# Score banks read in pairs, one load on another queue, and new orders in a graph attention kernel

## The edit

- Eight PSUM tensors of one bank become four of two banks, `banks`; `bank[n]` is now a view of one half.
- All row maxima are taken by `row_maxima`, one instruction for the two banks of a pair, and all exponentials by `exps_of`.
- x of the second batch is loaded alone on ScalarE's queue; x of the third and fourth follows the value weights on SyncE's.
- `k_kept` becomes one semaphore for each batch.
- The orders of ScalarE, VectorE, TensorE and GpSimd and the bank tables are new. Of TensorE's fillers (`keep_busy`) some are moved or dropped. `prepare`, `scores_both(0, 0, 0, 1, 1, 1)` and `keep_values(3)` change sides of the branch. `weigh` is defined and not called.

```diff
+        banks = [ctx.enter_context(nc.psum_tensor(f"banks{n}", [128, 2, 512], F32)) for n in range(4)]
+        bank = [banks[n // 2][:, n % 2, :] for n in range(8)]
...
-                sp.dma_start(x_rest[:], a["x_t"].rearrange("d (b i) -> d b i", i=N)).then_inc(rest_in, 16)
                 sp.dma_start(wvb[:, 0:2], a["w_v"][:, 0:2]).then_inc(wv_in, 16)
+                sp.dma_start(x_rest[:, 1:B - 1, :], a["x_t"][:, N:].rearrange("d (b i) -> d b i", i=N)).then_inc(rest_in, 16)
...
+                nc.scalar.dma_start(x_rest[:, 0, :], a["x_t"][:, 0:N]).then_inc(second_x_in, 16)
                 exp_table()
...
+                def exps_of(b, c, pp):
+
+                    act.wait_ge(st_mm, 8 * b + 4 * c + 2 * pp + 2)
+                    if b > 0:
+                        act.wait_ge(pv_mm, QUADS * (b - 1) + 2 * c + pp + 1)
+                    both = slice(4 * c + 2 * pp, 4 * c + 2 * pp + 2)
+                    nc.scalar.activation(probs[:, both, :], banks[pp][:, :, :], ACT.Exp).then_inc(exp_done, 2)
...
+                def row_maxima(b, c, pp):
+
+                    dve.wait_ge(s_mm, SCORE_AT[b, c, 2 * pp + 1])
+                    nc.vector.tensor_reduce(neg_max[b][:, c, :, 2 * pp:2 * pp + 2].rearrange("p j u -> p u j"),
+                                            banks[pp][:, :, :].rearrange("p u (j i) -> p u j i", j=2), AX,
+                                            ALU.max, negate=True).then_inc(s_max, 2)
...
                 keep_busy(7)
-                make_qk(0)
-                keep_busy(2, 4)
-                pe.wait_ge(k_kept, 1)
-                make_qk(1)
+                make_qk(0); make_qk(1)
+                keep_busy(2, 0)
                 scores(0, 0)
-                pe.wait_ge(k_kept, 2)
+                pe.wait_ge(q_kept, 2)
                 make_qk(2)
...
                 pe.wait_ge(s_max, 20)
                 scores_both(1, 0, 0, 2, 1, 1)
-                keep_busy(5, 7)
+                keep_busy(4, 5)
                 pe.wait_ge(exp_done, 10)
```

More of the change, by code:

```diff
@@ L66 @@
 MAX_OF_BATCH = [max(SCORE_AT[b, c, p] for c in range(NC) for p in range(4)) for b in range(B)]
-Q_BANK, K_BANK, V_BANK = (7, 6, 5, 5), (6, 5, 7, 7), (6, 7, 6, 6)
-FLAG_BANK, PREP_BANK, TURN_MAX_BANK = 7, 5, (6, 7, 7, 6)
-SUM_BANK = (((7, 7), (7, 7), (0, 0), (7, 4)),
[3 rows of a table removed]
[L74 to L80, removed]
+Q_BANK, K_BANK, V_BANK = (7, 5, 5, 6), (6, 4, 7, 5), (6, 7, 7, 6)
+FLAG_BANK, PREP_BANK, TURN_MAX_BANK = 5, 6, (7, 6, 6, 6)
+SUM_BANK = (((6, 6), (6, 6), (1, 1), (4, 6)),
[3 rows of a table added]
+TURN_BANK = (((6, 6), (6, 6), (7, 7), (1, 4)),
+             ((7, 7), (3, 3), (3, 3), (4, 3)),
+             ((3, 3), (5, 5), (2, 2), (2, 4)))
+HID_BANK = (((6, 5), (6, 5), (7, 1), (1, 4)),
+            ((7, 4), (2, 7), (2, 7), (2, 3)))
+WH_BANK, FRONT_BANK = ((1, 6, 5, 4), (1, 7, 2, 3)), ((7, 3, 6, 3), (5, 2, 3, 5))
+BACK_BANK = ((5, 7, 3, 5),)
 MIX = 4
-MIX_OF = ((4, 4), (4, 4), (4, 4), (4, 0))
+MIX_OF = ((4, 4), (4, 4), (4, 4), (4, 3))
 FRONTS = ((1, 2, 3, 5), (1, 2, 3, 4))
@@ L171, in build @@
         adj_here, late_in = sems("adj_here", 2), sems("late_in", 2)
-        first_in, rest_in, wv_in, wv_more_in, rows_in, xtok_in = (sem(n) for n in (
-            "first_in", "rest_in", "wv_in", "wv_more_in", "rows_in", "xtok_in"))
+        first_in, second_x_in, rest_in, wv_in, wv_more_in, rows_in, xtok_in = (sem(n) for n in (
+            "first_in", "second_x_in", "rest_in", "wv_in", "wv_more_in", "rows_in", "xtok_in"))
         warm_ready, const_ready, ones_ready, base_ready, zeros_ready = (sem(n) for n in (
@@ L177, in build @@
             "q_bias_ready", "vw_ready", "abc_ready", "rows_summed"))
-        qk_mm, q_kept, k_kept, v_mm, v_ready = (sem(n) for n in (
-            "qk_mm", "q_kept", "k_kept", "v_mm", "v_ready"))
+        qk_mm, q_kept, v_mm, v_ready = (sem(n) for n in ("qk_mm", "q_kept", "v_mm", "v_ready"))
+        k_kept = sems("k_kept", B)
         prep_mm, prep_kept, coded, biased = (sem(n) for n in ("prep_mm", "prep_kept", "coded", "biased"))
@@ new lines, in _ @@
+                exps_of(0, 1, 0); exps_of(0, 1, 1); keep_max(1); invert_denominators(0); exps_of(1, 0, 0)
+                exps_of(1, 0, 1); exps_of(1, 1, 0); exps_of(1, 1, 1); keep_max(2); keep_turned(0, 0); gelu_table()
+                hidden_act(0, 0, 0); hidden_act(0, 0, 1); exp_table(); exps_of(2, 0, 0); invert_denominators(1)
+                exps_of(2, 0, 1); exps_of(2, 1, 0); exps_of(2, 1, 1); keep_max(3); exps_of(3, 0, 0)
+                exps_of(3, 0, 1); keep_turned(1, 0); invert_denominators(2); exps_of(3, 1, 0); exps_of(3, 1, 1)
@@ new lines, in _ @@
+                keep_turned(0, 1); gelu_table(); hidden_act(1, 0, 0); hidden_act(1, 0, 1); edges(0, 0, 0)
+                edges(0, 0, 1); exp_table(); hop_exps(0, 0, 0); invert_denominators(3, 0); hop_exps(0, 0, 1)
+                keep_turned(2, 0); scale_wh(0, 0, 0); scale_wh(0, 0, 1); invert_denominators(3, 1); gelu_table()
+                hidden_act(2, 0, 0); keep_turned(1, 1); hidden_act(2, 0, 1); keep_turned(3, 0, 0)
+                keep_turned(3, 0, 1); edges(1, 0, 0); edges(1, 0, 1); hidden_act_of(3, 0, 0); hidden_act_of(3, 0, 1)
@@ new lines, in _ @@
+                second_input(0); exp_table(); hop_exps(1, 0, 0); hop_exps(1, 0, 1); edges(0, 1, 0)
+                scale_wh(1, 0, 0); scale_wh(1, 0, 1); edges(0, 1, 1); keep_turned(2, 1); keep_turned(3, 1, 0)
+                hop_exps(0, 1, 0); keep_turned(3, 1, 1); second_input(1); hop_exps(0, 1, 1); edges(2, 0, 0)
+                edges(2, 0, 1); scale_wh(0, 1, 0); scale_wh(0, 1, 1); edges(3, 0, 0); hop_exps(2, 0, 0)
+                edges(3, 0, 1); scale_wh(2, 0, 0); hop_exps(2, 0, 1); hop_exps(3, 0, 0); scale_wh(2, 0, 1)
@@ L755, in program @@
                 def program(more):
+                    pe.wait_ge(s_max, 12)
+                    scores_both(0, 0, 0, 1, 1, 1)
+                    pe.wait_ge(v_ready, 4)
+                    prepare()
                     pe.wait_ge(exp_done, 2)
@@ L763, in program @@
                     scores_t(0, 1)
-                    values(0, 0, 1, more); turn_max(1)
+                    values(0, 0, 1, more)
+                    pe.wait_ge(prep_kept, 1)
+                    turn_max(1)
                     pe.wait_ge(exp_done, 8)
@@ L799, in program @@
                     scores_t(2, 1)
[L800 to L801 removed]
+                    values(2, 0, 0, more)
+                    pe.wait_ge(sum_kept[0], 2)
                     turn_max(3)
[L803 removed]
+                    values(2, 0, 1, more)
                     pe.wait_ge(exp_done, 24)
                     scores_t(3, 0)
[L806 removed]
+                    values(2, 1, 0, more); turn(1, 0); values(2, 1, 1, more)
@@ L807, in program @@
                     pe.wait_ge(exp_done, 28)
                     scores_t(3, 1)
[L809 to L812, removed]
+                    hidden(1, 0, 0)
+                    pe.wait_ge(sum_kept[1], 1)
+                    hidden(1, 0, 1)
+                    turn(0, 1)
+                    pe.wait_ge(exp_done, 30)
                     attention_sum(2)
-                    pe.wait_ge(edge_ready[0], 2)
@@ L815, in program @@
-                    hidden(1, 0, 1)
                     values(3, 0, 0, more)
                     pe.wait_ge(sum_kept[0], 3)
+                    front_wh(0, 0)
+                    front(0, 0)
+                    pe.wait_ge(exp_done, 32)
                     values(3, 0, 1, more)
-                    ff_sum(1, 0, 0); values(3, 1, 0, more); ff_sum(1, 0, 1); values(3, 1, 1, more)
+                    ff_sum(1, 0, 0); values(3, 1, 0, more); ff_sum(1, 0, 1)
+                    pe.wait_ge(edge_ready[0], 2)
@@ L820, in program @@
+                    turn(2, 0)
+                    values(3, 1, 1, more)
                     pe.wait_ge(sum_kept[1], 2)
-                    turn(2, 0)
+                    attention_first(3)
+                    hidden(2, 0, 0)
                     pe.wait_ge(wh_ready[0], 2)
-                    attention_first(3)
-                    back_first(0, 0); hidden(2, 0, 0); back_first(0, 1); attention_second(3, 0); turn(1, 1)
-                    attention_second(3, 1); hidden(2, 0, 1); ff_sum(2, 0, 0)
@@ L826, in program @@
-                    pe.wait_ge(second_in, 1)
-                    front_wh(1, 0)
-                    pe.wait_ge(hid_act[0], 6)
-                    front(1, 0)
-                    turn(3, 0, 0); ff_sum(2, 0, 1)
-                    pe.wait_ge(turned[0], 4)
-                    turn(3, 0, 1)
-                    hidden_of(3, 0, 0); hidden_of(3, 0, 1)
-                    pe.wait_ge(sum_kept[1], 3)
-                    front(0, 1)
-                    ff_sum_of(3, 0, 0); ff_sum_of(3, 0, 1)
+                    hidden(2, 0, 1)
@@ L837, in program @@
+                    attention_second(3, 0); turn(1, 1); attention_second(3, 1); back_first(0, 0); ff_sum(2, 0, 0)
```

(99 more changed lines are left out.)

125 lines of the change are left out of this document (33 added, 92 removed), and 6 rows, old and new, of the table SUM_BANK.

## The computation

```python
# layer 0: 8 heads of 16, relations r = 0..3, H heads side by side
q, k = x @ Wq + bq, x @ Wk + bk
attn = softmax(q @ k.T / 4)                       # per head
out = sum((attn * (adj == r)) @ (x @ Wv[r] + bv[r]) for r in range(4))
x = ln(x + out @ Wo + bo)
x = ln(x + gelu(x @ W1 + b1) @ W2 + b2)
# layer 1: two graph attention hops, then a relu feed-forward
def gat(h, W, a):
    Wh = h @ W
    e = leaky_relu(Wh @ a[:F] + (Wh @ a[F:]).T, 0.2)
    return softmax(where(adj > 0, e, -9e15), axis=1) @ Wh
h = gat(gat(x, W1, a1), W2, a2)
h = ln(x + h)
return ln(h + relu(h @ w_ff1 + b_ff1) @ w_ff2 + b_ff2)
```

## Where the time went without the edit

| what | us |
|---|---|
| median of 3 runs | 125.64 (125.58 to 125.69) |
| the profiled execution's own time | 125.67 |
| its span, slowest core | 123.8 |
| TensorE busy | 106.9 (86%) |
| VectorE busy | 100.7 (81%) |
| ScalarE busy | 83.7 (68%) |
| GpSimd busy | 47.9 (39%) |

### Its profile

How to read it: one execution, slowest core, us unless ns; L and a number is a source line. 1 busy time by engine, 2 the same in 40 slices (tenths; PEclk the granted TensorE clock), 3 DMA queues, 4 the chain that set the end, 5 groups by cost and what they waited for, 6 DMA issues and landing times.

```text
span 123.8 us, 2675 instructions; the slowest of 8 cores (122.3 to 123.8 us)
## 1 busy us (share of the span) xinstructions
PE 106.9 (86%) x942; PEld 78.2 (63%) x942; DVE 100.7 (81%) x310; ACT 83.7 (68%) x207; POOL 47.9 (39%) x71
## 2 busy tenths in 40 slices
PE   5989789697799799999979999998977999999800
PEld 5957565334364465764466578987774889899700
DVE  6239996999799895999989877587979799979560
ACT  4257912554252879953899989789999998836730
POOL 3108999600000270002790337838500567553000
PEclk9999999999999999999999999999999999999995
DMA  4999994000000000000000000000000000010130
GB/s 88 215 286 296 251 326 135 3 0 5 0 0 0 8 0 0 0 5 0 0 0 0 5 3 0 8 0 0 0 3 0 0 5 0 0 45 7 36 84 14
DMA packets 2560, 5.66 MB, mean 46 GB/s; under 512 B 240, under 2 KB 1264, under 8 KB 2416
## 3 DMA queue, kind: packets, MB, share of 16 engines
q1 hardware_dynamic: 2544, 5.45, 16.0%
HBM read 4.93 MB, written 0.52 MB: 44 GB/s over the span
## 4 chain that ended last, share of the span: by engine, by line
PE 40%; DVE 25%; ACT 18%; issue 6%; DMA 4%; POOL 2%; SPq 0%; ACTq 0%; DVEq 0%
DVE neg_max L973 8%; PE bank L667 6%; PE bank L594 6%; PE bank L518 5%; PE bank L512 5%; PE bank L658 5%; ACT probs L361 5%; DMA x_rest<-in_x_t 4%; ACT att L418 4%; DVE probs_one L991 3%; ACT hid L403 3%; PE bank L619 3%; DVE norm L1078 2%; ACT hid L412 2%; PE bank L649 2%
## 5 line engine op out<-in xcount | busy, mean ns | idle before, releaser
L291 POOL TENSOR_TENSOR inv_std<-var_eps,mhalf 128x2 f32<-128x2 f32 (+1 forms) x15 | 10.1, 681 | 48.8 <-DVE var_eps L1071 48.5
L361 ACT ACTIVATE probs<-bank 128x512 f32<-128x512 f32 x32 | 17.1, 601 | 12.4 <-PE bank L522 12.3
L973 DVE TENSOR_REDUCE neg_max<-bank 128x2 f32<-128x512 f32 x32 | 20.1, 685 | 4.2 <-PE bank L512 4.1
L991 DVE SCALAR_TENSOR_TENSOR probs_one<-codes,probs 128x1024 f32<-128x1024 int8 x16 | 19.6, 1230 | 1.0 <-ACT probs L361 0.6
L272 POOL TENSOR_TENSOR resid<-norm,rows 128x256 f32<-128x256 f32 (+1 forms) x15 | 12.7, 847 | 6.7 <-DVE norm L1078 6.7
L518 PE MATMUL bank<-q_eo,k_f 32*128 32x512 f32 x64 | 12.5, 638 | 2.8 <-DVE neg_max L973 2.1
L512 PE MATMUL bank<-k_f,q_eo 32*128 32x256 f32 x128 | 12.6, 400 | 1.9 <-ACT probs L361 1.3
L667 PEld LDWEIGHTS bank<-w_late,hid 128*128 128x128 f32 x96 | 11.9, 191 | 2.3 <-issue 1.4
L667 PE MATMUL bank<-w_late,hid 128*128 128x128 f32 x96 | 13.3, 281 | 0.1
L658 PE MATMUL bank<-ff_in,w_late 128*128 128x256 f32 x48 | 12.4, 387 | 0.1
L394 ACT ACTIVATE hid<-bank,first 128x256 f32<-128x256 f32 x24 | 9.8, 476 | 2.2 <-PE bank L658 2.1
(11 more groups left out here) (102 smaller groups left out, 226.4 us busy)
## 6 DMA issues: line engine op xcount, KB each, us to landing
adj_in<-in_adj_t SPq DMA_DIRECT2D x2, 512.0 KB, 7.9
w_late<-in_w_late SPq DMA_DIRECT2D x1, 1024.0 KB, 15.2
rows<-in_rows SPq DMA_DIRECT2D x1, 704.0 KB, 11.8
wvb<-in_w_v SPq DMA_DIRECT2D x2, 256.0 KB, 10.3
x_tok<-in_x_tok SPq DMA_DIRECT2D x1, 512.0 KB, 12.6
w_late<-in_w_late SPq DMA_DIRECT2D x1, 385.0 KB, 9.9
x_rest<-in_x_t SPq DMA_DIRECT2D x1, 384.0 KB, 5.4
out<-norm SPq DMA_DIRECT2D x3, 128.0 KB, 1.9
```

What stands on the lines that cost most here:

```text
L291: nc.gpsimd.tensor_tensor(inv_std[b][:, part], var_eps[b][:, part], mhalf[:, part], ALU.pow).then_inc(inv_done[n], 1)
L361: nc.scalar.activation(probs[:, 4 * c + p, :], bank[p][:, :], ACT.Exp).then_inc(exp_done, 1)
L973: nc.vector.tensor_reduce(neg_max[b][:, c, :, p], bank[p][:, :].rearrange("p (j i) -> p j i", j=2), AX, ALU.max, negate=True).then_inc(s_m ...
L991: nc.vector.scalar_tensor_tensor(out=by_head(probs_one[:, both, :]), in0=here, scalar=1.0, in1=src, op0=ALU.is_equal, op1=ALU.mult).then_i ...
```

## On the chip

Slower: a run takes 1.4% more time than it did.

The kernel after takes 1.0145 of the time of the kernel before (95% interval 1.0121 to 1.0170), which is 127.4 to 127.6 us against 125.66: slower by 1.8 us. This comparison rests on two executions of the kernel after, 127.36 and 127.58 us; in four further ones two neighbouring cores ran at a granted clock of 0.82, their spans were 133 to 135 us and the kernel took near 136 us (the raw median is 136.06), and these are left out.

The account below looks back on a forecast made before the run. No engine was taken as saturated from 21 to about 53 us; TensorE is nearly full later, so early gains must come from the score stage. 125.64 - 1.2 - 0.3 = 124.1 us, range 122.8 to 125.6 us.

Parts of the forecast that it names:

- The orders, counted as zero: All engines' new orders and bank tables: TensorE's work, 11.9 of 12 us busy, changes little; counted zero, with a wide margin.
- Double maxima, 2 us of VectorE's time: Row maxima on VectorE: one double takes 1.15 us, from 1.29, saving about 0.12 in each of 16, 2 us.
- Double exponentials, 2 us of ScalarE's time: Exponentials on ScalarE: a pair takes 0.95 us against 1.08 in a row, saving about 2 us of 17.1.
- 1.2 us of both on the path: Score stage: overlapping savings of double maxima and exponentials shorten the path by 1.2 us, later-starting double reads included.
- The beginning, 0.3 us: Start: second batch's projection follows the first at once, maxima begin about 0.5 us before 9.17 us; counted 0.3 us.
- The named way to the other side: Double reads return TensorE's first bank about 0.6 us later, plus few new waits: 126.2 us; chance of slower 0.16.

## Afterwards

### Why the prediction was wrong

I forecast 124.1 us and faster; the kernel takes 1.0145 of the time of before, about 127.5 us. The main cause is the new order of all work after the beginning, with its bank tables. With the double reads and the new beginning put into the kernel before, everything later left as it was, the time was 1.0009 (0.998 to 1.0037) of before. With the new orders kept and every read single again it was 1.0139 (1.0087 to 1.0190). Measured between two calls of the same core, the new orders lose 1.5 us between 18 and 62 us and 0.45 us after 76.

- **The orders, counted as zero.** This step failed. I argued that the orders and banks change little in the amount of TensorE's work, 11.9 busy us of 12 from 63 to 75 us. That says nothing of waits. An engine fed by others can be made to wait with the same work: from 56 to 76 us TensorE is busy 18.8 us now and was busy 19.2. With the double reads and the new beginning kept, the new orders up to 76 us alone gave 1.0160 (1.0104 to 1.0217), 127.5 us and so all of the loss within the intervals; those after 76 us alone gave 1.0093 (1.0063 to 1.0123).
- **What the new middle does, as far as it is shown.** Two layer norms are applied by VectorE after GpSimd has made the inverse deviation. In the new list VectorE sits idle before them for 0.62 and 0.60 us, in the old list for neither. GpSimd's instruction takes 0.72 us when it begins before VectorE's mask; in the new list it begins 0.07 and 0.17 us behind the start of one and takes 1.74 and 1.63 us. Moving calls at these two places alone was tried: with the first sum and its statistics ahead of a mask, and one batch's statistics ahead of the other's normalisation, these waits fell from 1.2 to 0.2 us. Other waits of VectorE grew by 0.7 us, for scores and for exponentials, and the stretch to the denominators of batch 2 became 0.4 us shorter (44.46 to 44.05 us, before it was 42.90). That is about a quarter of the middle's loss; the rest stays open.
- **What that does not explain.** The kernel with these two moves still took 1.0144 (1.0111 to 1.0178); its median core came 0.6 us earlier over the compared executions (124.8 to 124.2 us), its slowest 0.1 (125.7 to 125.6). With nine fillers of TensorE's added in both, the same two moves brought the median core from 124.9 to 124.1 us and the slowest from 126.0 to 125.2. So few executions cannot tell whether the kernel's time follows the typical core. One other difference of the new list was not tried: the keep of batch 0's second sum, 0.41 us of VectorE's time, goes ahead of the splitting of batch 3's maxima. That the bank tables by themselves cost anything was not tried either.
- **The late part.** It loses 0.45 us on cores whose granted clock stayed full. TensorE's waits there fit it, 2.9 us against 2.3 from 84 to 104 us, with 1.9 against 0.9 for the weighted values from ScalarE; no run tests that. On some cores of some executions the clock fell as well (0.59 between 94 and 98 us, after a stretch in which TensorE was busy 0.92 of 2 us), which cost them about 0.7 us more (38.58 to 38.74 us against 38.01 to 38.05). With fillers in those waits no profiled core had the fall, but neither had the kernel with the two moves alone, and the time was 1.0190 (1.0136 to 1.0243), no better.
- **Double maxima, 2 us of VectorE's time.** The mechanism was right and the size twice too large: I took 1.15 us for one against 1.29 for two single ones, and it took 1.23, as long as the mask over 1,024 elements that I had named beside it. All maxima together keep VectorE busy for 19.2 us against 20.1. A formula of the Trainium skill ("VectorE: DVE Perf Modes", section on the TRN2 errata) gives 120 cycles and one for each element at 0.96 GHz for a PSUM source: as an estimate, 1.19 us for 1,024 elements and 0.66 for 512. The trace agrees roughly on the mean of one instruction (1.22 and 0.685), but two in a row took 1.29 and not twice 0.66, so a merger gave back 0.06 us and not the 0.13 of the formula.
- **Double exponentials, 2 us of ScalarE's time.** I took 0.95 us for a pair against 1.08. It took 1.02, and all of them 15.8 us against 17.1: 1.3 us.
- **1.2 us of both on the path.** With the double reads alone in the kernel before the time was 0.9988 (0.9960 to 1.0016), 0.15 us less. This term was mis-sized by about 1 us; the median core came from 123.1 to 122.85 us, and the stretch to the denominators of batch 2 from 42.90 to 42.80.
- **The beginning, 0.3 us.** The first maximum did start 0.4 us earlier (8.73 against 9.17 us), as forecast, but with double reads and new beginning together the kernel took 1.0009, no less than with the reads alone. What is gained there does not reach the end.
- **The named way to the other side.** I gave 126.2 us for it: double reads that hold two banks, with a few new waits. Its first half is refuted by the reads alone, which cost nothing; its second half, new waits on engines that work through fixed lists, is what happened, and it cost more. I had put the chance of slower at 0.16, and as a bundle with the double reads; that the time came out on this side does not make that account right.

### What to carry to other kernels

Where a change bundles a saving in instructions with new orders on several engines, price the orders as a risk of their own: the instruction saving can be read from durations, the order only from what stands between a producer and its consumer on every list. Look first for chains that leave an engine for a short detour (here variance, GpSimd, normalisation), and see what the engine starts meanwhile. Here the detour took 0.72 us of GpSimd when it began ahead of VectorE's mask and up to 1.75 us when it began behind the mask's start, so a short instruction between the variance and the mask, as in the old list's second place (0.48 us of statistics at 57.58, the mask only at 57.97), lets the detour begin in time. A wait that is taken away can come back as another: 1.0 us of waits gone left 0.4 us gained. Compare kernels by stretches between two calls of the same core, since the cores of one execution are up to 1 us apart before 20 us, and a fast profile can look like a gain.

### What the hardware showed that I had not expected

Merging two neighbouring PSUM reads into one instruction saved 0.06 us of 1.29 on VectorE and 0.06 us of 1.08 on ScalarE. GpSimd's inverse deviation over 128x2 elements took 0.55 to 0.93 us, and 1.59 to 1.75 us whenever it began while VectorE's mask was running; it then ended 0.55 to 0.59 us after the mask. In kernels with TensorE's waits near 93 us the granted clock fell on some cores and not on others of the same program (0.59 on core 0 and 1.00 on core 5 from 94 to 98 us, after 0.92 and 0.90 us busy of 2).
